# Three unused tensors that move the matmul operands of a transformer layer onto 512-byte boundaries

## The diff under test

Three tensors that nothing reads or writes are made ahead of `xq`, behind `mx1` and ahead of `ff_lo`. They hold 384, 128 and 416 bytes per partition. No instruction is added, removed or moved: each engine has the same list of instructions as before, and only addresses differ.

```diff
@@ class Shared
+        sb("align_shared", [P, 96])
         self.xq, self.xk = sb("xq", [P, KT, CH], f32r), sb("xk", [P, KT, CH], f32r)
         self.xm = sb("xm", [P, (CH // P) * H])
         self.ident, self.slope = sb("ident", [P, P]), sb("slope", [P, NH])
         self.mx, self.mx1 = sb("mx", [P, 3 * BPH * HPG]), sb("mx1", [P, BPH * HPG])
+        sb("align_stage", [P, 32])
@@ def finish
         var_eps, std, rstd0, ratio, fix, rstd = ([sb(f"ln{k}{n}", [P, 1]) for n in range(2)] for k in range(6))
+        sb("align_last", [P, 104])
         wf_lo_all = sb("ff_lo", [P, KT, H], f32r)
```

## What the kernel has to compute

```python
qkv = hidden_states @ Wqkv                       # [1024, 1024 + 64]
scores = einsum('bqhd,bkd->bhqk', q, k) * d ** -0.5
scores = where(causal, scores + slope[h] * (pos_k - pos_q), -1e30)
attn = einsum('bhqk,bkd->bqhd', softmax(scores), v).reshape(B, S, H)
x = layernorm(x + attn @ Wo)
w = weight + (quantize_dequantize(weight) - weight)
x = layernorm(x + einsum('bsd,od->bso', x, w) + bias)
```

## The kernel as it stood

| tensors | before |
|---|---|
| `xq`, `xk`, `xm`, `ident` | 128 |
| `wq_hi`, `wq_lo`, `wkv`, `xt_hi1`, `xt_lo1`, `stage` | 0 |
| `fo_hi`, `fo_lo`, `q2`, `k2`, `q3_1`, `v`, `probs`, `ones` | 0 |
| `ff_lo`, `at_hi`, `at_lo`, `y`, `yb`, `yt_lo`, `z` | 96 |

### Profiler output for the unedited kernel

The page is one execution under the profiler, slowest core; times in us unless marked ns, Lnnn a source line. Parts: engine busy times, 40 slices in busy tenths (PEclk is TensorE's granted clock), DMA queues, the critical chain, the costliest instruction groups (busy, mean ns, idle before and its releaser), DMA issues.

```text
span 2283.8 us, 36024 instructions
## 1 busy us (share of the span) xinstructions
PE 2235.8 (98%) x12280; PEld 1519.5 (67%) x12280; DVE 1662.1 (73%) x5002; ACT 999.3 (44%) x1950; POOL 919.2 (40%) x558
## 2 busy tenths in 40 slices
PE   7999999899999999999999999999999999999998
PEld 6888888655555555555555555547888888888886
DVE  6977768868888888888888888836555555555554
ACT  4222222157777777777777777760101010101010
POOL 0000000047888788887888787861010101101010
PEclk9999999989999999999999999999999999999999
DMA  6555553644433442443233323256232333232320
GB/s 223 194 180 188 196 192 134 183 109 104 108 79 96 113 103 77 105 108 99 59 94 90 81 68 95 58 203 162 75 101 83 101 83 98 86 98 85 93 73 28
DMA packets 179837, 257.02 MB, mean 113 GB/s; under 512 B 15446, under 2 KB 105686, under 8 KB 179306
## 3 DMA queue, kind: packets, MB, share of 16 engines
q1 hardware_dynamic: 179510, 254.87, 38.3%
q10 hardware_dynamic: 180, 0.33, 0.0%
HBM read 166.89 MB, written 87.20 MB: 111 GB/s over the span
## 4 chain that ended last, share of the span: by engine, by line
PE 71%; ACT 4%; DVE 3%; issue 1%; SPq 1%; DMA 0%; POOL 0%; ACTq 0%; POOLq 0%; DVEq 0%
PE pf L1392 30%; PE pa L1130 12%; PE pa L240 12%; PE pa L1114 11%; PE pa L1154 5%; ACT probs L1219 4%; DVE xm L259 2%; PE pf L1417 1%; DMA xk<-recip_d 0%; SPq L1292 0%; PE pa L249 0%; POOL probs L1085 0%; POOL probs L1071 0%; DVE probs L1240 0%; DVE late L1259 0%
## 5 line engine op out<-in xcount | busy, mean ns | idle before, releaser
L1219 ACT ACTIVATE probs<-pa,slope 128x512 f32<-128x512 f32 (+3 forms) x1536 | 773.5, 588 | 245.2 <-PE pa L1114 154.5
L259 DVE CUSTOM_DVE_ANT_0 xm<-pa,xm 128x128 bf16<-128x128 f32 (+1 forms) x1488 | 750.7, 554 | 137.5 <-PE pa L240 124.0
L1085 POOL TENSOR_TENSOR probs<-probs 128x1024 f32<-128x1024 f32 x252 | 686.7, 2725 | 108.7 <-PE pa L1130 87.3
L1489 POOL TENSOR_TENSOR yb<-y,xm 128x1024 f32<-128x1024 f32 x32 | 76.6, 2395 | 659.8 <-DVE z L1502 644.5
L1130 PE MATMUL pa<-probs,v 128*32 128x512 f32 (+3 forms) x3072 | 308.6, 497 | 2.9 <-POOL probs L1071 2.9
L1446 ACT ACTIVATE ln<-ln 128x1 f32<-128x1 f32 x64 | 13.0, 203 | 498.8 <-DVE ln L1522 498.8
L1071 POOL TENSOR_SCALAR_AFFINE_SELECT probs<-probs 128x512 f32<-128x512 f32 x256 | 159.4, 635 | 108.0 <-ACT probs L1219 108.0
L1392 PE MATMUL pf<-ff_lo,xk 128*128 128x512 f32 x512 | 200.4, 391 | 0.0
L1064 POOL MEMSET credit<- 128x1 f32 x4 | 0.2, 98 | 468.7 <-POOLq L348 468.7
L656 ACT ACTIVATE q_hi<-ps,qscale 128x512 fp32r<-128x512 f32 x64 | 43.9, 688 | 292.1 <-PE ps L552 276.9
L1392 PE MATMUL pf<-fo_hi,xk 128*128 128x512 f32 x512 | 166.8, 397 | 0.0
(11 more groups left out here) (154 smaller groups left out, 4283.5 us busy)
## 6 DMA issues: line engine op xcount, KB each, us to landing
xm<-in_L_attn_hidden_states SPq DMA_DIRECT2D x8, 2048.0 KB, 9.3
q_hi_d<-q_hi SPq DMA_DIRECT2D x64, 256.0 KB, 2.0
q_lo_d<-q_lo SPq DMA_DIRECT2D x64, 256.0 KB, 2.5
att_d<-att SPq DMA_DIRECT2D x64, 256.0 KB
xm<-in_L_attn_hidden_states SPq DMA_DIRECT2D x32, 512.0 KB, 3.7
out<-z SPq DMA_DIRECT2D x32, 512.0 KB, 2.6
q<-q_hi_d SPq DMA_DIRECT2D x62, 256.0 KB, 6.0
xq<-q_hi_d SPq DMA_DIRECT2D x44, 256.0 KB, 5.7
```

What stands on the lines that cost most here:

```text
L259: nc.vector.tensor_tensor_reduce(out=unused[:, 0:keys], in0=bank[:, 0:keys], in1=sh.distance[:, d0:d0 + keys], scale=1.0, scalar=-3e38, op ...
L1085: nc.gpsimd.tensor_tensor(o, o, probs[:, source % PR, h0:h1, 0:N], ALU.add).then_inc(add_done, 1)
L1219: nc.scalar.activation(probs[:, n % PR, h, 0:N], sc_ps[sc_ring.bank[use]][:, at:at + N], ACT.Exp, scale=slope[:, bass.ds(g * HPG + h, 1)]) ...
L1489: nc.gpsimd.tensor_tensor(yb[:, :], y[:, u, :], bias[:, :], ALU.add).then_inc(yb_done, 1)
```

## On the chip

Faster: a run takes 0.76% less time than it did.

| | before | after |
|---|---|---|
| median of 6 runs each | 2288.38 us (2284.79 to 2289.76) | 2269.81 us (2266.66 to 2277.22) |
| span of the profiled execution | 2283.8 us | 2269.8 us |

The ratio is 0.9924, with an interval from 0.9914 to 0.9933: 18.6 us less, where 16.2 were forecast. From line 160 on the numbers of lines are 2 higher than before, and from line 1313 on 3 higher: 552 is now 554, 1240 is 1242, 1392 is 1395.

The account below looks back on a forecast made before the run. TensorE was taken to bound project and finish, and a loop of TensorE, ScalarE and VectorE attend. Project's 3.7 and finish's 12.5 us sum to 16.2, from 2289.73 to 2273.5 us; range 2264 to 2280.

Parts of the forecast that it names:

- Project: Stage project: steps 2, 4 and 6 save 1.00 us each, 144 matmuls of step 0 save 4.8 ns each; 3.7 us.
- Finish: Stage finish: chains of 96 matmuls reach the flat pace, saving 0.39 us in each of 32 steps; 12.5 us.
- The term that failed: Finish: a chain of 96 falls from 22.28 to 21.89 us, a saving of 0.39 us per step.
- The upper bound of 13.8 us: Finish: the most it could gain, 32 x 0.43 us, if nothing has to settle.
- Attend: Stage attend: 86 matmuls per step read the moved tensors or their partners, but step length doesn't follow the slots; 0 gain.
- The comparison of slots: Attend: score matmuls average 416 ns with both operands at 128 (slot 0), 410 at 0 (slot 2); no sign that holds.
- B: Theory from the experiments: moving and stationary operand must begin at the same place past a multiple of 512 bytes.
- the 13.2 us of the upper bound: Attend: gain if all 86 x 4.8 ns x 32 counted; the rival that attend gains as well had 10 in 100.
- Other engines and transfers: VectorE's split takes 680 ns at 128, 681 at 0; first load into xm at most 0.2 us either way; 0.
- The reason: Project and finish: an operand, moving or stationary, is slow when it begins off a multiple of 512 bytes; 16.2 us.
- the place, not the offset: Rival: the memory regions touched at once slow a matmul, so nothing would change, 2289.7 us; 9 in 100.

Follow-up runs that it names:

- experiment 10: TensorE alone, runs of 4, 8 and 24 matmuls between fp32 groups, and chains walking through offsets; a round of 24 took 6.67 us matched, 6.77 unmatched.
- experiment 9: The change plus two pads that give some of attend's matmuls unequal operand offsets; 2268.36 us, ratio 0.9911 to the kernel before.
- Experiment 6: TensorE alone with more offsets, row counts and columns; matched chains took 22.40 to 22.41 us with row counts by turns, 21.78 with 116 throughout.
- 7 and 8: Attend's scores read 96 rows instead of 116, on the change (2268.30 us, ratio 0.9917) and on the kernel before (2286.16 us, ratio 0.9996).
- Experiment 3: The change without its first tensor, so that every operand begins at 128; 2271.51 us, ratio 0.9927 to the kernel before.
- experiment 4: TensorE alone, chains of 96 matmuls with operands at several offsets; 128 against 0 took 22.40 us, 128 against 128 took 21.78.
- experiments 1 and 2: The change without the tensor ahead of ff_lo: 2277.44 us, ratio 0.9951; with only that tensor: 2287.72 us, ratio 0.9998; both against the kernel before.

## Review

### Why the prediction was right, and its reason wrong

**Project: right.** 3.7 us forecast, 3.8 measured between the starts of steps 0 and 7: steps 2, 4 and 6 gave 0.99 to 1.03 each, and the 144 matmuls of step 0 gave 0.65 (forecast 0.69). For step 0 the pace shows the cause, 232.5 ns before and 227.7 after; the length of those 144 doesn't, because the ten longer distances among them add up to 7.2 to 8.8 us from kernel to kernel, and they take 37.7 to 38.9 us in the kernels with matching operands, 38.3 to 40.0 in the others.

**Finish: the gain right, its term too small.** 12.5 us forecast, 14.8 measured: 29 full steps give 0.475 each, and the stage's shorter first and last parts 1.0 together. The term that failed is 22.28 less 21.89, because its two numbers are measured in two ways. The new chain was added up from start to start, and so measured it is 21.88 us in the mean: the forecast of 21.89 was right. The old chain's 22.28 comes from the chain of waits, which begins a chain of 96 where the transposes end, though its first matmul starts beneath them, and ends it with the last matmul's end. From start to start the old chain is 22.36 us:

```profile
1598.39 0.48 PE L1392 MATMUL pf<-fo_hi,at_hi 128*128 128x512 f32 x1
...
1620.75 1.03 PE L1417 MATMUL pf<-ident,y 128*128 128x128 f32 x8
```

The same two rows after the change, against the chain of waits' 1643.88 and 21.78:

```profile
1643.64 0.48 PE L1395 MATMUL pf<-fo_hi,at_hi 128*128 128x512 f32 x1
...
1665.50 1.04 PE L1420 MATMUL pf<-ident,y 128*128 128x128 f32 x8
```

22.36 less 21.89 is 0.47, the measured gain. The upper bound of 13.8 us had the same fault, and the measured value lies above it.

**Attend: right, partly by luck.** 0 forecast, 0 measured. The comparison of slots that it rested on couldn't show an effect: slot 0 reads 128 against 128 and slot 2 reads 0 against 0, which by B are both matched. Only slot 1 was partly unequal (59 of its 86 matmuls read `q3_1` at 0 with `xk` at 128), in one step of three; at 6.6 ns each that is some 4 us in all (an estimate), so the 13.2 us of the upper bound weren't there to gain. They didn't show: the steps by slot are 32.90 to 32.91 us before and 32.91 after. The reason given, that the flat pace needs a stretch of undisturbed matmuls, fits experiment 10, where the gain grows with the run, and experiment 9, where unequal offsets cost attend nothing. It isn't the whole account: in 10 even a run of 4 gains 1.7 ns per matmul, and nothing of that is seen in attend. Experiment 6 has a second thing that keeps the slow pace, the change of the row count, but taking it away (7 and 8) left attend's distances at 232 to 234 ns. What keeps them there stays open.

**Other engines and transfers: right.** VectorE's split (line 818) has medians of 680 and 681 ns, as in the earlier trace rows.

**The reason: wrong.** The step that failed is "it doesn't seem to matter which of the two is off, and after the change none is". The first half was the key, read too quickly. The earlier trace rows show that one operand off is slow whichever it is, and that the pair with none off is fast. A long chain with both off by the same isn't there: such pairs occur only among others in the dense layer, and in attend's slot 0 and half of slot 1, where nothing shows either way. The prediction filled that case in, and the result couldn't test it. Experiment 3 did: both off by 128 is as fast as none off. The forecast came out by luck in this respect: in project and finish the change brings every operand to 0 and every pair to equal at once, so either reading gives the same number. The rival "the place, not the offset" fell in the same experiment, and so does the note on cachelines in "SBUF — State Buffer" of the Trainium skill as a way to judge such a pair: 0, 96 and 128 all keep to it, and 96 or 128 against 0 costs 3% (experiment 4).

**The span's surroundings: wrong, without effect.** I took 5.9 us from the profiled span to the median as what lies around an execution. After's profiled execution has 2271.5 us against a span of 2269.8, and all runs have 1.7 to 1.8. By these the profiled execution of before took about 2285.5 us (an estimate: 2283.8 and 1.7), less than each of its first three runs. It did no harm because the sum was also taken from the median.

### What to carry to other kernels

Where TensorE runs long, undisturbed chains of float32r matmuls that each load new weights, give the moving and the stationary operand the same start modulo 256 bytes in their partition; here that was worth 6.6 of 233 ns per matmul. Bringing one operand to a boundary helps only where its partner lies there too (experiments 1 and 2). Chains whose pairs change offset from one matmul to the next aren't covered by this. Read it from the distance between starts in a settled stretch. Before you name a cause from two cases that differ in one number, write down the pair that the cause forbids and the trace doesn't hold, and run that pair: one left-out tensor was enough here.

### What the runs showed of the hardware that I had not expected

- The pace of a chain of 128x512 float32r matmuls, ns between starts behind the first 20, moving against stationary offset: 226.7 for 0/0, 128/128, 96/96, 256/0, 0/256, 384/128, 384/384; 232.3 to 232.5 for 384/0, 0/384, 256/128; 233.3 to 234.3 for 128, 96, 32, 192 and 160 against 0 and reversed, 0/64 and 96/128 and reversed; 228.9 for 64/0. The Trainium skill, "TensorE: Matmul & The Clock Gate", section "Wait — 56ns, not 53.3ns?", has 215.7 ns at this width; no chain here came under 226.7.
- A change of the row count from one matmul to the next costs as much as unequal starts: 233.3 ns. With unequal starts as well, 96 and 116 by turns take 240.0 ns, but 116 and 128, or 96 and 128, still 233.3.
- A wait and a signal on each matmul cost nothing when they are long satisfied: 226.7 ns.
- The first step of finish differs by 2.7 us between two executions of the same kernel (28.1 and 25.4); a gain of that size is not to be read from two spans.
